# Two gate-weight instructions of VectorE moved, two TensorE steps exchanged, two expert products in plain fp32

## The chip, the cores and the metric
One Trainium2 chip, all 8 cores, each with its own 16 of the 128 batches. The metric is the device time of the slowest core in microseconds (us). TensorE is PE in the profile (its weight loads PEld), VectorE is DVE, ScalarE is ACT, GpSimd is POOL, SyncE is SP.

## The reference
A block of gated cross attention and a mixture of experts, on x of 128 x 64 x 128 in fp32:

```python
x = x + tanh(g_xattn) * attention(layernorm(x), ctx)      # 16 heads of 8, softmax
h = layernorm(x)
router_logits = h @ gate_w.T                              # 16 experts
_, sel = top_k(router_logits + expert_bias, 4)
rw = softmax(router_logits at sel)                        # gate weights, 0 elsewhere
routed = sum over e: g[:, e:e+1] * (silu(h @ w1[e].T) * (h @ w3[e].T) @ w2[e].T)
shared = silu(h @ sw1.T) * (h @ sw3.T) @ sw2.T
x = x + tanh(g_ffn) * (shared + routed)
```

Each core has 1024 tokens; every expert is computed for every token and weighted by its gate (zero for 12 of 16).

## The kernel before
Each core's 1024 tokens lie in four quarters of 256. The attention works quarter by quarter; the experts work on two chunks of 512 tokens, each with 17 steps (16 experts and the shared one), so f runs from 0 to 33. In chunk 0 the shared one comes first (f = 0), in chunk 1 last (f = 33).

One list, ORDER (lines 67 to 111), sets the order of all steps. Each engine walks through the whole list and issues its own part of each step, so that an engine's queue is in the order of the list, and the engines meet through semaphores alone. A step that an engine has no part in costs it nothing.

The steps of the attention: scores n (16 matmuls a pair of batches at a time, line 544) fill one of two PSUM banks, max n on DVE (line 933) reduces it and frees the bank. neg n (lines 939 and 941) turns a quarter's maxima into two fp16 terms, maxT n transposes them on PE (550), ACT copies them (690) and issues the DMA that puts them as rows under q_diag (353). st n computes the transposed scores (561), ACT takes exponentials twice (696 to fp32, 698 to fp16), POOL subtracts (1055), pv multiplies by v (580 to 582), norm divides (946, 952). diag n builds the block-diagonal queries of quarter n from q_stack (DVE, line 907, for n of 0 and 1; ACT, line 684, for 2 and 3); it waits for the queries' way through DRAM (SP, lines 398 and 407). v_split splits v into high and low fp16 (ACT 653, POOL 1042).

After the attention ln2 normalises (ACT 704), x2T transposes on PE (588), ACT writes the high part (709), and x2_rest on DVE the low one (969). Products of the experts' first layer run as three fp32r matmuls of rounded high and low parts: `up(f, which)`, lines 484 to 486, 512 columns each, up1 for w1 and up3 for w3. Both up and logits wait for the low part of both quarters of the chunk.

The router's logits use gate weights that are split in the same way: gate_terms (lines 922 and 924) rounds the 16 columns and subtracts. Both are DVE instructions, and DVE alone has a part in this step. PE's step logits (598, 599) waits for them by c_gate. The router is a chain of short DVE instructions (806 to 844) with an exponential on ACT in between (714, step gexp), for which ACT loads a table. From the gates come gate_b, the gates of an expert spread over 128 partitions, for the first eight experts of chunk 0 by PE and ACT (spread, 611 and 729), for the others by DMA through DRAM (SP, 420 and 432).

For each f: up1, silu on ACT (734), up3, the product with silu on DVE (982, hid), the product with the gate on POOL (1072, gated_hid), and down, which adds to the chunk's output in PSUM. Down has two forms (lines 460 to 471). For `split(f)`, ACT rounds gated_hid (746), DVE subtracts (991), and PE runs three fp32r matmuls (465 to 467); otherwise PE takes gated_hid and the weights w2_s in plain fp32 (470), one instruction that the profile shows as two matmul records:

```python
            return SPLIT <= f < LAST          # split(f): 9 <= f < 33
```

w_rest n (POOL, 1049) writes the low parts of the weights w1 and w3, w2_split those of w2. y (ACT 755) scales the chunk's sum, out transposes it (627), adds x1 (997) and SP stores it.

Of the kernel before, what the change touches and what calls it, by code (L numbers as in the profile page):

```python
# [53 lines left out]
SPLIT = 9  # L54
# [16 lines left out]
    ("v_split", 0), ("max", 0), ("q_slow", 1), ("scores", 2), ("max", 1), ("scores", 3), ("q_rest", 1),  # L71
    ("k_slow", 1), ("max", 2), ("q_slow", 2), ("max", 3), ("k_rest", 1), ("neg", 0), ("maxT", 0), ("v", 2),
    ("q_rest", 2), ("v_sum", 2), ("k_slow", 2), ("q_stack", 1), ("v_split", 1), ("v_split", 2), ("k_stack", 1),
    ("k_rest", 2), ("diag", 1), ("q_stack", 2), ("k_stack", 2), ("router", 0, 6), ("max", 4), ("max", 5),
    ("ones", 0), ("w_rest", 0), ("st", 0), ("st", 1), ("st", 2), ("st", 3), ("scores", 4), ("scores", 5),
    ("w_high", 0), ("scores", 6), ("w_high", 1), ("scores", 7), ("max", 6), ("max", 7), ("diag", 2),
    ("neg", 1), ("maxT", 1), ("pv", 0), ("pv", 1), ("scores", 8), ("w_rest", 1), ("pv", 2), ("w_high", 2),
# [1 line left out]
    ("st", 7), ("norm", 0), ("max", 9), ("max", 10), ("scores", 11), ("pv", 3), ("max", 11), ("pv", 4),  # L79
    ("pv", 5), ("norm", 1), ("diag", 3), ("norm", 2), ("pv", 6), ("neg", 2), ("pv", 7), ("scores", 12),  # L80
    ("norm", 3), ("ln2_stats", 0), ("ln2_stats", 1), ("maxT", 2), ("scores", 13), ("max", 12), ("scores", 14),
    ("max", 13), ("ln2_scale", 0), ("gate_terms", 0), ("scores", 15), ("w_rest", 2), ("max", 14),
    ("ln2_scale", 1), ("x2T", 0), ("max", 15), ("x2T", 1), ("x2_rest", 0), ("st", 8), ("st", 9), ("neg", 3),
    ("x2_rest", 1), ("logits", 0), ("up1", 0), ("router", 0, 0), ("up1", 1), ("maxT", 3), ("router", 0, 1),
    ("router", 0, 2), ("router", 0, 3), ("router", 0, 4), ("router", 0, 5), ("up3", 0), ("pv", 8), ("pv", 9),
# [22 lines left out]
    ("down", 25), ("down", 26), ("split", 29), ("split", 30), ("split", 31), ("up1", 33), ("down", 27),  # L108
    ("down", 28), ("split", 32), ("up3", 33), ("down", 29), ("down", 30), ("down", 31), ("down", 32),
    ("down", 33), ("out", 0), ("y", 1), ("out", 1),  # L110
]

# [12 lines left out]
def build(nc, x, ctxT, mask, pack_a, pack_b, w1T, w2T, w3T, out):  # L125
    with ExitStack() as ctx:
        def sb(name, shape, dt=F32):
            return ctx.enter_context(nc.sbuf_tensor(name, shape, dt))
# [46 lines left out]
        q_stack = sb("q_stack", [KROWS, GROUPS, TOKENS], F16)  # L175
# [31 lines left out]
        with ExitStack() as attention:  # L207

            def attention_sb(name, shape, dt):
                return attention.enter_context(nc.sbuf_tensor(name, shape, dt))  # L210

            k_stack = attention_sb("k_stack", [KROWS, GROUPS, TOKENS], F16)
# [70 lines left out]
        LAST = STEPS * len(CHUNKS) - 1  # L283
# [33 lines left out]

        def split(f):

            return SPLIT <= f < LAST  # L320

        def gated_ready(eng, f):

# [117 lines left out]
        def _(pe):  # L441
# [10 lines left out]
            def down(f):  # L452

                c, s = divmod(f, STEPS)
                w = expert(f) + 1
                if s == 0:
                    take(Y[c], y_c, 2 * c + 2)
                if f == 0:
                    pe.wait_ge(d_w2, 16)
                if split(f):  # L460

                    pe.wait_ge(w2_lo, len(PIECES))
                    pe.wait_ge(u_lo, f - SPLIT + 1)
                    dst, hi, lo = bank[Y[c]][:, 0:CH], gated_h[f % ROUNDED], gated_l[f % ROUNDED]
                    pe.matmul(dst, w2_h[:, w, :], hi[:, :], start=(s == 0), stop=False)  # L465
                    pe.matmul(dst, w2_l[:, w, :], hi[:, :], start=False, stop=False)  # L466
                    pe.matmul(dst, w2_h[:, w, :], lo[:, :], start=False, stop=(s == STEPS - 1)).then_inc(w2_mm, 1)  # L467
                    return
                gated_ready(pe, f)
                pe.matmul(bank[Y[c]][:, 0:CH], w2_s[:, w, :], gated_hid[f % GATED][:, :], start=(s == 0),  # L470
                          stop=(s == STEPS - 1)).then_inc(w2_mm, 1)
# [159 lines left out]
        def _(act):  # L631
# [6 lines left out]
            for step, n, *more in schedule():  # L638
# [102 lines left out]
                if step == "split":  # L741

                    gated_ready(act, n)
                    after(act, w2_mm, n - ROUNDED + 1 if split(n - ROUNDED) else 0)
                    act.wait_ge(pv_mm, 2 * TILES)
                    act.activation(gated_h[n % ROUNDED][:, :], gated_hid[n % GATED][:, :], ACT.Copy).then_inc(u_hi, 1)  # L746
# [386 lines left out]
```

## Time and profile before

| | |
|---|---|
| device time, median of 3 runs | 161.28 us (160.75 to 161.52) |
| span of the profiled execution, slowest core (core 4) | 160.2 us |
| time around that span, against the three runs | 0.6 to 1.3 us |
| spans of the 8 cores | 157.1 to 160.2 us |
| PE busy | 124.7 us (78%), 787 matmuls |
| DVE busy | 114.9 us (72%) |
| ACT busy | 93.5 us (58%) |
| POOL busy | 94.2 us (59%) |
| chain that ended last | PE 53%, DVE 20%, DMA 8%, ACT 8%, issue 4%, SP's queue 4% |

The profiled execution's own device time is not listed apart from the three runs; its span is what the rows below belong to. All rows give microseconds from the start of the span. In the chain, each piece runs up to the start of the next one. A matmul's record is longer than its spacing from the next, for matmuls are pipelined. "[idle before <-X]" is the time for which the engine waited ahead of the instruction, and whose end it waited for.

### The profile page before, as it was taken

The page shows a single profiled execution, that of the slowest core. Times are in us where ns is not written, and L with a number is a line of the kernel's source. Part 1 is how long each engine was busy: PE and PEld are TensorE (multiplying, and loading weights), DVE is VectorE, ACT ScalarE, POOL GpSimd, SP SyncE. Part 2 cuts the span into 40 slices and gives each one's busy share as a digit, 9 for nine tenths or more (in the row PEclk, how much of TensorE's full clock was granted, in tenths as well). Part 3 has the DMA queues.
Part 4 walks back from the last instruction along what each step waited for, and adds up shares of the span by engine and source line. Part 5 has one row for each costly group of instructions (what it writes and reads, how often), then busy time and mean ns, then how long its engine had stood idle before and what let it go on. Part 6 is the DMA issues. An engine that isn't in the chain of part 4 may idle for free.

```text
span 160.2 us, 2612 instructions; the slowest of 8 cores (157.1 to 160.2 us)
## 1 busy us (share of the span) xinstructions
PE 124.7 (78%) x787; PEld 89.1 (56%) x787; DVE 114.9 (72%) x282; ACT 93.5 (58%) x170; POOL 94.2 (59%) x92
## 2 busy tenths in 40 slices
PE   5229479425277264998999999899899999999992
PEld 2027365104254252854776776667688788688661
DVE  0467976467472999464676479949998978799953
ACT  3007433695979952969998352586457165575611
POOL 8922030268958684507999983493658596567700
PEclk9999955975555555559999999999999999999999
DMA  4992902458007000000000299835999999100004
GB/s 122 197 294 59 332 11 66 113 132 172 17 6 274 8 4 0 6 4 0 12 2 0 35 114 156 144 87 82 118 97 168 183 148 230 27 0 2 0 4 131
DMA packets 10623, 14.25 MB, mean 89 GB/s; under 512 B 1098, under 2 KB 6218, under 8 KB 10482
## 3 DMA queue, kind: packets, MB, share of 16 engines
q1 hardware_dynamic: 10058, 13.27, 41.2%
q10 hardware_dynamic: 552, 0.82, 1.8%
q8 instruction: 7, 0.11, 0.3%
q14 instruction: 6, 0.05, 0.1%
HBM read 12.64 MB, written 1.38 MB: 88 GB/s over the span
## 4 chain that ended last, share of the span: by engine, by line
PE 53%; DVE 20%; DMA 8%; ACT 8%; issue 4%; SPq 4%; ACTq 0%; DVEq 0%
PE bank L484 10%; PE bank L486 9%; PE bank L485 9%; PE bank L470 5%; DMA x_s<-in_x 4%; DVE gated_l L991 4%; DMA q_stack<-q_scr 4%; ACT q_diag L684 3%; PE bank L465 3%; SPq L407 2%; PE bank L466 2%; PE bank L467 2%; DVE hid L982 2%; PE bank L561 2%; DVE row_max L933 2%
## 5 line engine op out<-in xcount | busy, mean ns | idle before, releaser
L1072 POOL TENSOR_TENSOR gated_hid<-hid,gate_b 128x512 f32<-128x512 f32 x32 | 44.9, 1423 | 20.6 <-DVE hid L982 16.3
L734 ACT ACTIVATE silu<-bank 128x512 f32<-128x512 f32 x34 | 20.2, 598 | 21.9 <-PE bank L486 14.0
L484 PE MATMUL bank<-x_h,w_h 128*128 128x512 f32 x68 | 30.0, 442 | 0.7 <-DVE hid L982 0.7
L991 DVE TENSOR_TENSOR gated_l<-gated_hid,gated_h 128x512 fp32r<-128x512 f32 x24 | 28.5, 1231 | 1.0 <-ACT gated_h L746 0.9
L486 PE MATMUL bank<-x_l,w_h 128*128 128x512 f32 x68 | 27.6, 406 | 0.0
L485 PE MATMUL bank<-x_h,w_l 128*128 128x512 f32 x68 | 27.5, 405 | 0.0
L982 DVE TENSOR_TENSOR hid<-silu,bank 128x512 f32<-128x512 f32 x32 | 21.1, 681 | 6.0 <-ACT silu L734 2.5
L1055 POOL TENSOR_TENSOR probs_l<-probs,probs_h 128x512 f16<-128x512 f32 x16 | 18.1, 1158 | 11.7 <-ACT probs_h L698 11.5
L746 ACT ACTIVATE gated_h<-gated_hid 128x512 fp32r<-128x512 f32 x24 | 14.2, 627 | 5.6 <-POOL gated_hid L1072 2.6
L484 PEld LDWEIGHTS bank<-x_h,w_h 128*128 128x128 f32 x68 | 13.2, 194 | 6.0 <-issue 3.3
L544 PE MATMUL bank<-k_stack,q_diag 98*128 98x64 f16 x128 | 9.1, 240 | 8.3 <-DVE q_diag L907 3.4
L933 DVE TENSOR_REDUCE row_max<-bank 128x8 f32<-128x512 f32 x16 | 10.4, 684 | 6.5 <-PE bank L544 6.4
L485 PEld LDWEIGHTS bank<-x_h,w_l 128*128 128x128 f32 x68 | 13.2, 195 | 3.2 <-issue 0.7
L486 PEld LDWEIGHTS bank<-x_l,w_h 128*128 128x128 f32 x68 | 13.2, 194 | 3.2
L1042 POOL TENSOR_TENSOR v_l<-v_s,v_h 64x256 f16<-64x256 f32 (+1 forms) x6 | 5.0, 829 | 15.8 <-ACT v_h L653 15.5
L561 PE MATMUL bank<-q_diag,k_stack 100*64 100x256 f16 x64 | 7.4, 348 | 8.8 <-ACT probs_h L698 5.4
L544 PEld LDWEIGHTS bank<-k_stack,q_diag 98*128 98x128 f16 x128 | 7.3, 127 | 10.7 <-DVE q_diag L907 4.1
L1049 POOL TENSOR_TENSOR w_l<-gate_b,w_h 128x640 fp32r<-128x640 f32 (+2 forms) x8 | 10.6, 1341 | 2.1 <-ACT w_h L667 2.1
L696 ACT ACTIVATE probs<-bank 128x512 f32<-128x512 f32 x16 | 9.8, 611 | 2.9 <-PE bank L561 2.8
L561 PEld LDWEIGHTS bank<-q_diag,k_stack 100*64 100x64 f16 x64 | 3.5, 131 | 12.8 <-issue 10.5
L465 PE MATMUL bank<-gated_h,w_h 128*128 128x512 f32 x24 | 9.6, 401 | 1.2 <-DVE gated_l L991 1.1
L470 PE MATMUL bank<-gated_hid,w_s 128*128 128x512 f32 x20 | 10.0, 597 | 0.0
(129 smaller groups left out, 254.2 us busy)
## 6 DMA issues: line engine op xcount, KB each, us to landing
gate_b<-gate_scr SPq DMA_DIRECT2D x4, 1024.0 KB, 18.4
gate_b<-gate_scr SPq DMA_DIRECT2D x2, 768.0 KB, 17.2
w_s<-in_w2T SPq DMA_DIRECT2D x1, 1088.0 KB, 6.4
gate_b<-in_w1T SPq DMA_DIRECT2D x2, 320.0 KB, 5.3
gate_b<-in_w3T SPq DMA_DIRECT2D x2, 320.0 KB, 6.0
gate_b<-gate_scr SPq DMA_DIRECT2D x1, 512.0 KB, 7.0
out_dram<-x_s SPq DMA_DIRECT2D x4, 128.0 KB, 1.9
pack_b_s<-in_pack_b ACTq DMA_DIRECT2D x1, 478.0 KB, 7.5
```

The lines of the kernel that those rows point to most:

```text
L465: pe.matmul(dst, w2_h[:, w, :], hi[:, :], start=(s == 0), stop=False)
L470: pe.matmul(bank[Y[c]][:, 0:CH], w2_s[:, w, :], gated_hid[f % GATED][:, :], start=(s == 0), stop=(s == STEPS - 1)).then_inc(w2_mm, 1)
L484: pe.matmul(dst[:, :], hi[:, w, :], x2_h[:, at], start=True, stop=False)
L485: pe.matmul(dst[:, :], lo[:, w, :], x2_h[:, at], start=False, stop=False)
L486: pe.matmul(dst[:, :], hi[:, w, :], x2_l[:, at], start=False, stop=True).then_inc(done, 1)
L544: last = pe.matmul(dst[:, at:at + SEQ], q_diag[0:SROWS, n % (2 * QB), g, 2 * jp:2 * jp + 2, :], k_stack[0:SROWS, g, n * SEQ:(n + 1) * SEQ] ...
L734: act.activation(silu[n % 2][:, :], bank[h_bank(n, 0)][:, :], ACT.Silu).then_inc(f_silu, 1)
L746: act.activation(gated_h[n % ROUNDED][:, :], gated_hid[n % GATED][:, :], ACT.Copy).then_inc(u_hi, 1)
L982: dve.tensor_tensor(dst[:, :], silu[n % 2][:, :], bank[h_bank(n, 1)][:, :], ALU.mult).then_inc(f_hid, 1)
L991: dve.tensor_tensor(gated_l[n % ROUNDED][:, :], gated_hid[n % GATED][:, :], gated_h[n % ROUNDED][:, :].bitcast(F32), ALU.subtract).then_in ...
L1055: pool.tensor_tensor(prob_l[n % RING][:, :], prob[n % RING][:, :], prob_h[n % RING][:, :], ALU.subtract).then_inc(p_lo, 1)
L1072: pool.tensor_tensor(gated_hid[n % GATED][:, :], hid[n % 2][:, :], gate_b[:, e, :], ALU.mult).then_inc(f_gated, 1)
```

## The change
The step gate_terms goes from between ln2_scale 0 and scores 15 to between k_rest 2 and diag 1. up1 0 goes ahead of logits 0. The steps split 31 and split 32 are dropped, and split(f) now ends at 30, so that down 31 and down 32 take the plain fp32 form.

```diff
-    ("k_rest", 2), ("diag", 1), ("q_stack", 2), ("k_stack", 2), ("router", 0, 6), ("max", 4), ("max", 5),
+    ("k_rest", 2), ("gate_terms", 0), ("diag", 1), ("q_stack", 2), ("k_stack", 2), ("router", 0, 6), ("max", 4), ("max", 5),
...
-    ("max", 13), ("ln2_scale", 0), ("gate_terms", 0), ("scores", 15), ("w_rest", 2), ("max", 14),
+    ("max", 13), ("ln2_scale", 0), ("scores", 15), ("w_rest", 2), ("max", 14),
     ("ln2_scale", 1), ("x2T", 0), ("max", 15), ("x2T", 1), ("x2_rest", 0), ("st", 8), ("st", 9), ("neg", 3),
-    ("x2_rest", 1), ("logits", 0), ("up1", 0), ("router", 0, 0), ("up1", 1), ("maxT", 3), ("router", 0, 1),
+    ("x2_rest", 1), ("up1", 0), ("logits", 0), ("router", 0, 0), ("up1", 1), ("maxT", 3), ("router", 0, 1),
...
-    ("down", 25), ("down", 26), ("split", 29), ("split", 30), ("split", 31), ("up1", 33), ("down", 27),
-    ("down", 28), ("split", 32), ("up3", 33), ("down", 29), ("down", 30), ("down", 31), ("down", 32),
+    ("down", 25), ("down", 26), ("split", 29), ("split", 30), ("up1", 33), ("down", 27),
+    ("down", 28), ("up3", 33), ("down", 29), ("down", 30), ("down", 31), ("down", 32),
...
-            return SPLIT <= f < LAST
+            return SPLIT <= f < LAST - 2
```

## Rows read from the trace of the kernel before

**Rows 1.** Span and mean granted clock of the slowest core.
```profile
core 4: 160.2 us, clock 0.861
```

**Rows 2.** Core 4, stages: length, busy PE, PEld, DVE, ACT, POOL, clock, DMA share, GB/s.
```profile
66.00:77.00 11.00, 10.20 (x91) 6.51 (x92) 7.02 (x37) 9.14 (x16) 5.19 (x6) 0.74 0.01 2
147.00:155.00 8.00, 7.49 (x32) 5.63 (x31) 7.08 (x8) 3.02 (x5) 3.51 (x3) 1.00 0.01 2
```

**Rows 3.** Chain that ended last, 59 to 68 us: start, length, what.
```profile
59.20 1.21 DVE gate_hl L922
60.43 1.45 DVE gate_hl L924
...
66.10 0.63 PE bank L484
...
67.58 0.43 PE bank L484
```

**Rows 4.** Timeline of all engines, 58 to 65 us: start, length, engine, line, operation.
```profile
58.75 1.18 PE L544 MATMUL bank<-k_stack,q_diag 98*128 98x64 f16 x16 [1.27 <-DVE row_max L933]
58.82 3.04 POOL L1049 TENSOR_TENSOR w_l<-gate_b,w_h 128x640 fp32r<-128x640 f32 x2
60.45 0.81 ACT L709 ACTIVATE x_h<-bank 128x256 fp32r<-128x256 f32 x2 [0.61 <-PE bank L588]
62.41 0.68 DVE L933 TENSOR_REDUCE row_max<-bank 128x8 f32<-128x512 f32 x1
63.23 1.06 PE L561 MATMUL bank<-q_diag,k_stack 100*64 100x256 f16 x8 [2.39 <-DVE row_max L933]
63.34 0.17 DVE L939 TENSOR_SCALAR neg_max<-row_max 128x32 f16<-128x32 f32 x1
63.54 0.19 DVE L941 SCALAR_TENSOR_TENSOR neg_max<-row_max,neg_max 128x32 f16<-128x32 f32 x1
63.65 0.42 DVE L969 TENSOR_TENSOR x_l<-bank,x_h 128x256 fp32r<-128x256 f32 x1
64.22 0.40 PE L598 MATMUL bank<-gate_hl,x_h 128*128 128x32 f32 x1
```

**Rows 5.** Timeline, 38 to 43 us, POOL and DVE.
```profile
38.68 4.49 POOL L1055 TENSOR_TENSOR probs_l<-probs,probs_h 128x512 f16<-128x512 f32 x4
...
40.23 0.74 DVE L939 TENSOR_SCALAR neg_max<-row_max 128x32 f16<-128x32 f32 x1
41.01 1.09 DVE L941 SCALAR_TENSOR_TENSOR neg_max<-row_max,neg_max 128x32 f16<-128x32 f32 x1
```

**Rows 6.** Timeline at the new place, POOL and DVE; then the chain there.
```profile
30.82 3.87 POOL L1042 TENSOR_TENSOR v_l<-v_s,v_h 64x256 f16<-64x256 f32 x4 [7.00 <-ACT v_h L653]
...
33.52 2.63 DVE L907 TENSOR_SCALAR q_diag<-q_stack,pack_b_s 98x1024 f16<-98x1024 f16 x4 [2.82 <-DMA q_stack<-q_scr]
...
33.57 6.28 DMA q_stack<-q_scr
```

**Rows 7.** Timeline of DVE and ACT around the router's exponentials, 69 to 72 us.
```profile
69.58 0.22 DVE L828 SCALAR_TENSOR_TENSOR shifted<-masked,top 128x64 f32<-128x64 f32 x1
...
70.25 1.28 ACT L714 ACT_TABLE_LOAD   x1 [0.60 <-ACT maxT_s L690]
```

**Rows 8.** Tail: timeline of POOL, DVE and PE from 148 us, and the chain's last product.
```profile
148.73 3.00 POOL L1072 TENSOR_TENSOR gated_hid<-hid,gate_b 128x512 f32<-128x512 f32 x2 [1.22 <-DVE hid L982]
...
150.50 1.78 DVE L991 TENSOR_TENSOR gated_l<-gated_hid,gated_h 128x512 fp32r<-128x512 f32 x1
...
152.43 0.47 PE L465 MATMUL bank<-gated_h,w_h 128*128 128x512 f32 x1 [0.51 <-DVE gated_l L991]
...
154.74 0.86 PE bank L470 x2
```

**Rows 9.** PE by microsecond: busy, clock, DMA share, GB/s (core 4, then core 7).
```profile
71.00:72.00 1.00, 1.00 (x22) 0.60 0.06 13
...
67.00:68.00 1.00, 1.00 (x19) 0.99 0.00 0
```

## The prediction
> **What bounds the kernel now.** I looked first at the spans of the cores: core 4 is the slowest [rows 1]. The sums below are for core 4. Its span of 160.2 us lies 1.1 us under the 161.28 us median of the three timed runs; I take that 1.1 us as work around the span that the change does not touch, and apply the difference to the median. Busy time by stage [rows 2] shows two stretches with little air: from 66 to 77 us PE is busy 10.2 of 11 us, with a granted clock that averages 0.74, and from 147 to 155 us PE and DVE are both busy over 7 of 8 us. Then the chain that ended last, read around the edited steps [rows 3]: the two instructions of the gate split stand in it one after the other, from 59.20 to 61.88 us. That is 2.7 us for 16 columns, and it is what the change can win. Between 66 us and the tail the chain is mostly PE at its work, so an earlier start there moves all that follows.
>
> **Part 1, the gate split moved.** At its old place DVE runs maximum 12 and 13, then the split, then maximum 14 and 15, x2_rest 0, neg 3, x2_rest 1; PE waits for the last of these before it goes on [rows 4]. Without the split the next thing that is late must be found, so I rebuild the stretch from the rows of [rows 4]:
> - The 16 matmuls of scores 14 and 15 run from 58.75 to 59.93 us; the first eight, half of 1.18, are done by 59.36. Maximum 14 starts there (0.68 us), maximum 15 follows scores 15 and ends at about 60.68 (before: 63.09).
> - ACT's two copies of the transposed x2, 0.81 us together, end at 60.86 and 61.26. x2_rest 0 (0.42 us) then runs from 60.9 to 61.3: now ACT is late, not DVE.
> - neg 3 took 0.17 and 0.19 us when POOL was idle. At 61.25 us POOL is still in its second w_l subtraction, which ends at 61.86. How much that costs is seen in an earlier neg [rows 5]: with POOL in its four probs_l subtractions (4.49 us from 38.68, so ends near 39.8, 40.9, 42.05, 43.2), the same two instructions took 0.74 and 1.09 us and ended at 40.97 and 42.10, each where a POOL instruction ended. The gate split shows the same (ends 60.40 and 61.88; POOL's ends 60.35 and 61.86). So I let neg 3's first instruction end at 61.9, the second at 62.15 and x2_rest 1 at 62.47.
> - Before, x2_rest 1 ended at 64.07. The gain is 1.6 us. If POOL did not hold neg 3, x2_rest 1 would end near 62.0 (gain 2.1 us); no more than the split's own 2.7 us can come. From below: if everything that now fits together had one more wait of a POOL instruction's length, 1.53 us, almost nothing would be left (0.1 us).
> The Trainium skill, SBUF — State Buffer, section Who interferes with whom, says that a VectorE instruction in a two-port mode or with two SBUF inputs is blocked for the whole of a GpSimd instruction that reads SBUF, while one with at most one SBUF input is not. By that rule neg 3 is held and the sum stays at 1.6 us; without it, 2.1 us.
>
> At the new place DVE waits 2.82 us for the second quarter's queries, until 33.52 us, while POOL runs four v_l subtractions of 0.83 us from 30.82 [rows 6]. The split starts at 30.7; at worst each of its two instructions is held by one of them: 0.2 + 0.2 us free, about 1.9 us held. Both fit into 2.82 us, so I cost them at nothing. Without that cover diag 1 starts up to 2 us late; that too would be mostly hidden, for the chain at this point is the transfer of q_stack for the later quarters, on its way until 39.85 [rows 6]. POOL could be held by at most 0.2 us, and it has idle time behind v_l. No DMA and no issue moves: the step has instructions on DVE alone, and its weights are there long before.
>
> **Part 2, up1 0 ahead of the logits.** On PE two blocks change places: the logits (64.22 to 66.10, 1.88 us) and up1 0 (66.10 to 67.58, 1.48 us) [rows 3, 4]. Both wait for x2_rest 1, so the block as a whole is neither longer nor earlier; what comes after it (up1 1, maxT 3) keeps its place. What gets later is the router on DVE, by 1.48 us against everything else. Its last link before the exponentials ended at 69.80, whereas ACT could start them only at 71.53, behind maxT 3, a DMA issue and a table load of 1.28 us that began at 70.25 [rows 7]. With the shift of 1.6 the router's last link comes at 69.80 - 1.6 + 1.48 = 69.7 and ACT is ready for it at 69.9. It fits by 0.2 us. One router instruction may also gain or lose a hold by POOL. I take 0, and bound it at +0.5 and -0.2. Silu 0 gets its input earlier, which nobody waits for: DVE uses it only with up3 0.
>
> **Part 3, two experts in plain fp32.** Down 31 and 32 use two fp32 matmul records of 0.43 us each, 0.86, as down 33 does, in place of three of 0.23 [rows 8]. Two downs: 2 x 0.17 = 0.34 us more PE time at the very end. Taken away are two ACT copies and two DVE subtractions. Do they matter? PE's only wait in the tail is down 30, which starts at 152.43, behind gated_l 30, a subtraction of 1.78 us from 150.50 to 152.28. It lies under POOL's last two multiplications (148.73 to 151.73), which stay. The subtractions of 31 and 32 come behind it and are done while PE works at down 30 and 31. So PE waits as long as before, and the net is +0.34 us. Lower bound: the wait of 0.5 us before down 30 goes too, net -0.2. Upper: down 33 is not late, as its product is at most where it was, so nothing is added.
>
> **Sum.** -1.6 + 0 + 0.34 = -1.26 us: span 158.9, time 161.28 - 1.26 = 160.0 us, or 0.8% less. About 0.5%, 0.8 us, is what a measurement of this kernel can tell from no change.
>
> **The rivals.**
> (a) The front gives more. neg 3 is not held and the clock comes earlier too: -2.1 - 0.3 + 0.34 = -2.1, or 159.2 us. Against it stand the two held instructions of [rows 5].
> (b) The shift is partly lost at PE's clock. Its granted clock rises in core 4 within the slice 71 to 72 us (mean 0.60), after PE had worked without a break since 63.23; in core 7 it was up (0.99) in the slice 67 to 68 [rows 9]. So the rise is not at one fixed place of the program's work, and the slowest core had it late. In the changed kernel PE runs st 8 and 9 from 60.9 to 61.9, then waits 0.7 us for x2_rest 1. If the rise stays at 71.8 where a rigid shift would put it at 70.2, PE runs 1.6 us more at 1.2 instead of 2.4 GHz, which is 0.8 us of work late; ACT's queue of exponentials hides little of it. Loss 0.7: time 160.7 us, no change by the bound. The Trainium skill, TensorE: Matmul & The Clock Gate, Part 1, says that the gate's window runs free, so that the same program warms up at different points; by that rule the rise is not tied to my shift.
> (c) The tail gains. With fewer DVE instructions the wait before down 30 goes: 161.28 - 1.6 - 0.2 = 159.5 us. Against it: gated_l 30 is ahead of those removed.
> (d) Slower. The wait of 0.7 us between st 9 and up1 0 costs the clock much more: the rise comes only at 78 us. That is 7.8 us behind the shifted one, so 3.9 us of PE work come late, less the idle time of about 0.9 us that PE has from 66 to 77 [rows 2]: +3.0, or 161.28 - 1.26 + 3.0 = 163.0 us. The gain is eaten up where the rise is 3 us later than it was (twice 1.26 + 0.9, less the 1.6 of the shift, is 2.7). Against it: from 147 to 155 us PE also waits 0.5 us once, and the clock is 1.00 throughout [rows 2, 8].
> (e) The change does not do what it says: the split still stands in the way, because diag 1's queries land early. Then the DVE work moves by its own length to a place off the chain, and only the 0.34 us of the tail and a part of the front are seen. The waits of [rows 6] speak against it. It is in (b)'s share.
>
> **How the numbers follow.** Forecast 0.50, (a) 0.14, (b) with (e) 0.23, (c) 0.07, (d) 0.06. The forecast's own spread is 0.6 us, for the slowest core need not be the same one: a fifth of it falls within 0.5%. Faster: 0.40 + 0.14 + 0.03 + 0.07 = 0.64; same: 0.10 + 0.19 = 0.29; slower: 0.06 and 0.01 of (b), 0.07. The range goes from (a) with its spread, 158.9, to beyond (b), 161.1; it leaves (d) out.
>
> **What would show it.** DVE's wait near 31 us falls from 2.8 to 0.9 to 2.4 us with the split in it; the two maxima 14 and 15 follow 12 and 13 at once; neg 3's first instruction lasts 0.6 us; st 8 starts 2.3 us earlier but up1 0 only 1.6 us before the old logits; a new PE wait of 0.7 us lies between. The exponentials of the router follow the table load with no wait. In the tail the wait before down 30 remains 0.5 us and down 31 to 33 take 0.86 us each. I am wrong if neg 3 takes 0.2 us, if the granted clock rises no earlier than before, or if down 30 starts with no wait.

## The result and the profile after

Against the kernel before, the changed kernel takes 0.9935 of the time (95% interval 0.9917 to 0.9954). Of 161.28 us that is 1.05 us less (0.7 to 1.3), or 160.2 us, where 160.0 was forecast. Now and then an execution of any of these kernels is some per cent longer, with a lower clock on one die; such executions are left out of this ratio and of all below.

The slowest core of the profiled execution is core 5 now. Its maxima 12 and 13 start at 57.91 us, to the hundredth where they started in core 4 of the kernel before, so the two timelines can be laid on each other without a shift. First the new place of the gate split, DVE and POOL (timeline: start, length, engine, line, operation, wait ahead):

```profile
29.82 0.75 DVE L895 SCALAR_TENSOR_TENSOR k_hl<-bank,pack_b_s,k_hl 128x512 f16<-128x512 f32 x1 [0.71 <-ACT k_hl L674]
30.49 0.17 DVE L922 CAST gate_hl<-pack_b_s 128x16 fp32r<-128x16 f32 x1
30.69 0.18 DVE L924 TENSOR_TENSOR gate_hl<-pack_b_s,gate_hl 128x16 fp32r<-128x16 f32 x1
33.47 2.61 DVE L907 TENSOR_SCALAR q_diag<-q_stack,pack_b_s 98x1024 f16<-98x1024 f16 x4 [2.60 <-DMA q_stack<-q_scr]
...
30.69 3.92 POOL L1042 TENSOR_TENSOR v_l<-v_s,v_h 64x256 f16<-64x256 f32 x4 [6.40 <-ACT v_h L653]
```

The two instructions that took 1.28 and 1.45 us at the old place take 0.17 and 0.18 here: the first starts 0.2 us ahead of POOL's subtractions, the second together with them. DVE still waits 2.60 us for its queries behind them [rows 6]. Then the stretch that the split has left, in the same core:

```profile
57.91 1.29 DVE L933 TENSOR_REDUCE row_max<-bank 128x8 f32<-128x512 f32 x2
59.37 1.29 DVE L933 TENSOR_REDUCE row_max<-bank 128x8 f32<-128x512 f32 x2 [0.17 <-PE bank L544]
60.86 0.42 DVE L969 TENSOR_TENSOR x_l<-bank,x_h 128x256 fp32r<-128x256 f32 x1 [0.20 <-ACT x_h L709]
61.20 0.70 DVE L939 TENSOR_SCALAR neg_max<-row_max 128x32 f16<-128x32 f32 x1
61.94 0.19 DVE L941 SCALAR_TENSOR_TENSOR neg_max<-row_max,neg_max 128x32 f16<-128x32 f32 x1
62.05 0.42 DVE L969 TENSOR_TENSOR x_l<-bank,x_h 128x256 fp32r<-128x256 f32 x1
...
58.82 3.04 POOL L1049 TENSOR_TENSOR w_l<-gate_b,w_h 128x640 fp32r<-128x640 f32 x2
...
60.81 1.07 PE L561 MATMUL bank<-q_diag,k_stack 100*64 100x256 f16 x8
62.52 0.80 PE L484 MATMUL bank<-x_h,w_h 128*128 128x512 f32 x1 [0.65 <-DVE x_l L969]
```

x2_rest 1 ends at 62.47 instead of 64.07 [rows 4]. ACT is late before x2_rest 0; neg 3's first instruction is held until 61.90, while POOL's second w_l ends at 61.86. PE waits 0.65 us between st 9 and up1 0. The exponentials, again without a wait behind the table load:

```profile
68.42 0.23 DVE L828 SCALAR_TENSOR_TENSOR shifted<-masked,top 128x64 f32<-128x64 f32 x1
...
68.55 1.28 ACT L714 ACT_TABLE_LOAD   x1 [0.60 <-ACT maxT_s L690]
69.84 0.26 ACT L714 ACTIVATE gexp<-shifted 128x64 f32<-128x64 f32 x1
```

The table load starts 1.70 us sooner than in [rows 7]. The router's last link is ready at 68.65, 1.2 us before ACT. One of its links had been long before, in core 4, under POOL's subtraction, and is short now, in core 5:

```profile
66.46 0.96 DVE L809 TENSOR_TENSOR biased<-lg,pack_b_s 128x64 f32<-128x64 f32 x1
66.04 0.23 DVE L809 TENSOR_TENSOR biased<-lg,pack_b_s 128x64 f32<-128x64 f32 x1
```

Then PE by microsecond (length, busy, clock, DMA share, GB/s), and the tail:

```profile
70.00:71.00 1.00, 1.00 (x9) 0.50 0.00 0
71.00:72.00 1.00, 1.00 (x4) 0.91 0.00 0
```

```profile
149.28 1.79 DVE gated_l L991
151.07 0.14 issue
151.20 0.47 PE bank L465
151.67 0.23 PE bank L466
151.91 0.24 PE bank L467
152.14 2.58 PE bank L470 x6
154.72 0.23 PE bank L627 x2
```

The clock rises at 71.2, 0.6 us sooner than in [rows 9], although everything PE does there is 1.7 us sooner. That compares one core with one core; as a mean of the 8 cores the rise comes only 0.2 us sooner (the table below). In the tail (the chain) gated_l 30 still takes 1.79 us under POOL's multiplications, down 30 starts right behind it, and three plain fp32 products take 2.58 us, 0.86 each.

### The profile page after: what moved, and what is told of

It reads as the page before. It is cut to its first block, busy times and chain, and to the rows that moved or that the text cites. A ratio compares the mean times of both kernels' runs of the same rounds, so it can differ in the third digit from the quotient of the medians.

```text
span 159.3 us, 2600 instructions; the slowest of 8 cores (155.3 to 159.3 us)
## 1 busy us (share of the span) xinstructions
PE 125.8 (79%) x785; PEld 88.5 (56%) x785; DVE 111.3 (70%) x280; ACT 92.8 (58%) x168; POOL 94.3 (59%) x92
## 4 chain that ended last, share of the span: by engine, by line
PE 44%; DVE 25%; ACT 9%; DMA 8%; issue 7%; SPq 4%; ACTq 0%; DVEq 0%
PE bank L484 8%; PE bank L486 7%; PE bank L485 7%; DVE gated_l L991 6%; DMA x_s<-in_x 4%; PE bank L470 4%; DMA q_stack<-q_scr 4%; DVE hid L982 4%; ACT q_diag L684 3%; SPq L407 2%; PE bank L500 2%; PE bank L465 2%; DVE x L952 2%; DVE row_max L933 2%; PE bank L466 2%
## 5 line engine op out<-in xcount | busy, mean ns | idle before, releaser
L991 DVE TENSOR_TENSOR gated_l<-gated_hid,gated_h 128x512 fp32r<-128x512 f32 x22 | 27.0, 1268 | 1.1 <-ACT gated_h L746 1.1
L1055 POOL TENSOR_TENSOR probs_l<-probs,probs_h 128x512 f16<-128x512 f32 x16 | 18.1, 1157 | 10.3 <-ACT probs_h L698 10.0
L746 ACT ACTIVATE gated_h<-gated_hid 128x512 fp32r<-128x512 f32 x22 | 13.0, 627 | 3.9 <-PE bank L467 1.5
L933 DVE TENSOR_REDUCE row_max<-bank 128x8 f32<-128x512 f32 x16 | 10.4, 686 | 6.8 <-PE bank L544 6.7
L486 PEld LDWEIGHTS bank<-x_l,w_h 128*128 128x128 f32 x68 | 13.2, 194 | 3.2
L485 PEld LDWEIGHTS bank<-x_h,w_l 128*128 128x128 f32 x68 | 13.2, 195 | 3.1 <-issue 0.7
L544 PE MATMUL bank<-k_stack,q_diag 98*128 98x64 f16 x128 | 8.6, 230 | 7.8 <-ACT q_diag L684 3.1
L544 PEld LDWEIGHTS bank<-k_stack,q_diag 98*128 98x128 f16 x128 | 6.7, 120 | 10.3 <-ACT q_diag L684 3.4
L470 PE MATMUL bank<-gated_hid,w_s 128*128 128x512 f32 x24 | 12.0, 607 | 0.0
L1049 POOL TENSOR_TENSOR w_l<-gate_b,w_h 128x640 fp32r<-128x640 f32 (+2 forms) x8 | 10.6, 1342 | 2.0 <-ACT w_h L667 2.0
L698 ACT ACTIVATE probs_h<-bank 128x512 f16<-128x512 f32 x16 | 9.8, 611 | 0.2 <-PE bank L582 0.2
L465 PE MATMUL bank<-gated_h,w_h 128*128 128x512 f32 x22 | 8.9, 403 | 1.2 <-DVE gated_l L991 1.1
```

The source lines that it names most:

```text
L485: pe.matmul(dst[:, :], lo[:, w, :], x2_h[:, at], start=False, stop=False)
L486: pe.matmul(dst[:, :], hi[:, w, :], x2_l[:, at], start=False, stop=True).then_inc(done, 1)
L544: last = pe.matmul(dst[:, at:at + SEQ], q_diag[0:SROWS, n % (2 * QB), g, 2 * jp:2 * jp + 2, :], k_stack[0:SROWS, g, n * SEQ:(n + 1) * SEQ] ...
L933: dve.tensor_reduce(row_max[:, n, :, :], bank[W[n % 2]].rearrange("p (g a n) -> p g a n", g=GROUPS, a=2), AX_X, ALU.max).then_inc(s_max, 1)
L991: dve.tensor_tensor(gated_l[n % ROUNDED][:, :], gated_hid[n % GATED][:, :], gated_h[n % ROUNDED][:, :].bitcast(F32), ALU.subtract).then_in ...
L1055: pool.tensor_tensor(prob_l[n % RING][:, :], prob[n % RING][:, :], prob_h[n % RING][:, :], ALU.subtract).then_inc(p_lo, 1)
```

## The experiments

Every kernel ran on all 8 cores. Ratios are to the kernel before on the same chip, with their 95% intervals. The slowest core changes from run to run, so the place of a difference is read from means over the 8 cores of one profiled execution of each kernel. They are worked out from the timelines of all cores as differences between the starts of the same instructions: from scores 14 (line 544, the pair that waits for a maximum) to the router's exponentials (gexp); from there to the next silu table load, behind which the experts run; from there to the first output transpose; and the sum of the three, called the way below. "Clock" is from scores 14 to the rise of PE's clock, mean and least to most of the 8 cores, from half-microsecond slices. All in us.

| kernel | to gexp | to table load | to output | sum | clock | ratio |
|---|---|---|---|---|---|---|
| before | 12.79 | 7.42 | 76.17 | 96.38 | 12.3 (10.7 to 13.3) | 1 |
| changed | 11.08 | 7.79 | 76.42 | 95.29 | 12.1 (10.4 to 13.3) | 0.9935 |
| e1_move | 11.13 | 7.32 | 76.07 | 94.53 | 10.1 (9.3 to 11.2) | 0.9891 |
| e2_up1 | 12.79 | 7.70 | 76.13 | 96.62 | 13.6 (12.1 to 15.0) | 1.0037 |
| e3_tail | 12.78 | 7.37 | 76.50 | 96.65 | 11.5 (10.4 to 13.2) | 1.0042 |
| e4_move_up1 | 11.07 | 7.74 | 76.12 | 94.93 | 12.0 (10.5 to 13.3) | 0.9919 |
| e5_neg | 10.39 | 7.34 | 76.23 | 93.96 | 9.3 (7.7 to 10.6) | 0.9870 |
| e6_pool | 10.62 | 7.36 | 76.06 | 94.03 | 9.6 (7.8 to 10.9) | 0.9871 |
| e7_only30 | 11.13 | 7.33 | 75.53 | 93.98 | 10.3 (8.8 to 10.8) | 0.9870 |
| e8_up1_up1 | 11.07 | 8.42 | 76.64 | 96.13 | 12.2 (6.9 to 15.3) | 1.0022 |
| e9_all | 10.39 | 7.35 | 75.51 | 93.25 | 9.5 (8.7 to 10.5) | 0.9830 |
| e10_all_up1 | 10.09 | 7.50 | 75.47 | 93.05 | 9.0 (4.0 to 12.2) | 0.9891 |

How well these columns repeat is seen in kernels that have the same code up to there. To the table load: 7.42 and 7.37 (before, e3_tail), 7.32 and 7.33 (e1_move, e7_only30), 7.79 and 7.74 (changed, e4_move_up1). The clock: 12.3 and 11.5, 10.1 and 10.3, 12.1 and 12.0. So 0.1 us of the middle part can be read, but not 0.8 us of the clock between two kernels alone. The ratios' intervals are 0.4 to 0.8% wide, and those of two changed kernels often overlap; where they do, it is the way that tells them apart.

**One part at a time.** e1_move:

```diff
-    ("k_rest", 2), ("diag", 1),
+    ("k_rest", 2), ("gate_terms", 0), ("diag", 1),
-    ("ln2_scale", 0), ("gate_terms", 0), ("scores", 15),
+    ("ln2_scale", 0), ("scores", 15),
```

> The gate split alone is moved; logits stay ahead of up1 0 and the tail stays in fp32r. Theory (the front is worth 1.6 us, of which the later rise of PE's clock takes back some 0.3): 1.3 us less than before, ratio 0.992. x2_rest 1 ends 1.6 us sooner against maximum 13, the router's exponentials start 1.6 to 1.7 us sooner against the same maximum, down 30's wait stays 0.5 us. Rival (the measured gain came from the exchange of up1 0 and logits or from the tail): no change, 0.998 to 1.002.

Measured 0.9891 (0.9851 to 0.9932). The way to the exponentials is 1.66 us shorter, as expected; nothing is taken back behind them: the clock rises 2.2 us sooner (1.4 against e3_tail, whose front is that of the kernel before), so about with the shift, and the sum is 1.85 us shorter. So along the way the move alone gives more than the whole change (the two ratios' intervals overlap), and the loss of 0.3 us that the expectation put down to the clock does not belong to it.

e2_up1:

```diff
-    ("x2_rest", 1), ("logits", 0), ("up1", 0),
+    ("x2_rest", 1), ("up1", 0), ("logits", 0),
```

> up1 0 ahead of the logits alone; the gate split stays at its old place. Theory: both steps wait for the same x2_rest 1, and the router has over 1.1 us of slack against ACT's table load, so nothing: ratio 0.999 to 1.001, exponentials of the router within 0.1 us of where they were against maximum 13. Rival (the exchange is a part of the gain, as silu 0 and the table load come sooner): 0.5 us less, 0.997. Rival on the other side (the router gets 1.5 us later and pulls the gates along): 0.5 us or more longer.

Measured 1.0037 (1.0010 to 1.0063): longer, as the second rival had it, but not in its way. The exponentials of the router start where they did (12.79). What is later is the clock, by 1.3 us (2.1 against e3_tail), and with it the step from the exponentials to the next table load, 7.70 instead of 7.42.

e3_tail:

```diff
-    ("split", 29), ("split", 30), ("split", 31), ("up1", 33), ("down", 27),
-    ("down", 28), ("split", 32), ("up3", 33),
+    ("split", 29), ("split", 30), ("up1", 33), ("down", 27),
+    ("down", 28), ("up3", 33),
...
-            return SPLIT <= f < LAST
+            return SPLIT <= f < LAST - 2
```

> Down 31 and 32 in plain fp32 alone, their two ACT copies and two DVE subtractions dropped. Theory: the wait before down 30 stays 0.5 us, from the start of down 30 to the first output transpose it is 3.35 instead of 3.01 us; 0.34 us longer, ratio 1.002. Rival (DVE bounds the tail, so dropping 1.3 us of its work shortens the way): the wait goes, 0.2 us or more less, ratio 0.999 or lower.

Measured 1.0042 (1.0020 to 1.0064), or 0.3 to 1.0 us longer; the last part of the way is 0.33 us longer, as expected. The 0.3 us lie at the lower end of the interval. In all 8 cores the wait before down 30 stays 0.5 us and its start lies 3.34 or 3.35 us ahead of the first output transpose, against 3.00 to 3.02 before. DVE does not bound this tail.

e4_move_up1 has the edits of e1_move and e2_up1.

> The changed kernel with the tail as before (all downs up to 32 in fp32r). Theory: the 0.34 us of the tail come back: 1.3 to 1.4 us less than before, ratio 0.991 to 0.992, 3.01 us from down 30 to the first output transpose. Rival (the tail in plain fp32 was part of the gain): longer than the changed kernel, ratio 0.9945 or higher.

Measured 0.9919 (0.9886 to 0.9953). The last part is 76.12, against 76.42 in the changed kernel, so the tail's 0.3 us come back. Against e1_move it is the exchange that costs: 0.42 us from the exponentials to the table load, with the clock 1.8 us later; the sum is 0.40 us longer. The two ratios alone would not show it, for their intervals overlap.

Whether it is the clock that costs this, or the order itself, can be read core by core. Here are two cores of the changed kernel, core 6 and then core 2: the router's exponentials, the next table load, and PE's slice in which the clock rose.

```profile
68.45 0.26 ACT L714 ACTIVATE gexp<-shifted 128x64 f32<-128x64 f32 x1
75.77 1.28 ACT L734 ACT_TABLE_LOAD   x1
67.00:68.00 1.00, 1.00 (x23) 0.62 0.03 7
...
68.22 0.26 ACT L714 ACTIVATE gexp<-shifted 128x64 f32<-128x64 f32 x1
76.43 1.28 ACT L734 ACT_TABLE_LOAD   x1
70.00:71.00 1.00, 1.00 (x8) 0.78 0.00 0
```

In core 6 the clock is up 0.7 us ahead of the exponentials and the table load follows them after 7.32 us; in core 2 it rises 2.2 us behind them, and it is 8.21 us. The other cores fit: in the changed kernel three cores have the rise 0.3 to 0.7 us ahead and take 7.32 to 7.38, five have it 1.3 to 2.2 us behind and take 7.78 to 8.21. In the kernel before, with the logits first, it lay between 2.1 us ahead and 0.5 us behind, and the time is 7.28 to 7.62; in e1_move between 1.8 ahead and 0.1 behind, with 7.28 to 7.50. At the same place of the rise both orders take about the same time, so the exchange costs what the later clock costs.

**Who held the gate split.** e6_pool leaves it where it was and moves POOL's subtraction:

```diff
-    ("scores", 15), ("w_rest", 2), ("max", 14),
+    ("scores", 15), ("max", 14),
-    ("x2_rest", 1), ("logits", 0),
+    ("x2_rest", 1), ("w_rest", 2), ("logits", 0),
```

> The kernel before with the gate split at its old place; only POOL's w_rest 2 goes from ahead of maximum 14 to behind x2_rest 1. Theory (the split took 2.7 us because POOL was in w_rest 2): at the same place its two instructions take 0.2 us each, neg 3's too, and x2_rest 1 ends 2 us sooner against maximum 13: 1.7 to 2.2 us less than before, ratio 0.986 to 0.990. Rival (two small instructions with fp32r output take 1.3 us each by themselves): no change, 0.999 or more. Price that may come with it: the router's links are held by w_rest 2 at its new place, at most 3 us in an idle time of 2.7 us.

Measured 0.9871 (0.9838 to 0.9903). Its timeline, core 5, DVE and then POOL:

```profile
58.10 1.29 DVE L933 TENSOR_REDUCE row_max<-bank 128x8 f32<-128x512 f32 x2
59.30 0.16 DVE L922 CAST gate_hl<-pack_b_s 128x16 fp32r<-128x16 f32 x1
59.50 0.17 DVE L924 TENSOR_TENSOR gate_hl<-pack_b_s,gate_hl 128x16 fp32r<-128x16 f32 x1
59.59 1.28 DVE L933 TENSOR_REDUCE row_max<-bank 128x8 f32<-128x512 f32 x2
61.05 0.42 DVE L969 TENSOR_TENSOR x_l<-bank,x_h 128x256 fp32r<-128x256 f32 x1 [0.17 <-ACT x_h L709]
61.39 0.17 DVE L939 TENSOR_SCALAR neg_max<-row_max 128x32 f16<-128x32 f32 x1
...
62.86 2.27 POOL L1055 TENSOR_TENSOR probs_l<-probs,probs_h 128x512 f16<-128x512 f32 x2 [3.81 <-ACT probs_h L698]
65.09 3.08 POOL L1049 TENSOR_TENSOR w_l<-gate_b,w_h 128x640 fp32r<-128x640 f32 x2
```

At its old place, between the same two maxima, the split takes 0.33 us once POOL is idle. So all but 0.3 of its 2.7 us were POOL's. The Trainium skill, SBUF — State Buffer, section Who interferes with whom, says that a VectorE instruction with two SBUF inputs contends with a GpSimd instruction that reads SBUF, and that a cast can; the trace agrees: 1.28 and 1.45 us against 0.16 and 0.17. The price that the expectation named came too: under POOL's subtraction at its new place two links of the router (lines 816 and 823) took 0.98 and 0.79 us instead of 0.17 and 0.20, but the last link was still ready 0.5 us ahead of the exponentials.

e5_neg takes e1_move and

```diff
-    ("st", 8), ("st", 9), ("neg", 3),
-    ("x2_rest", 1), ("logits", 0),
+    ("st", 8), ("st", 9),
+    ("x2_rest", 1), ("neg", 3), ("logits", 0),
```

> e1_move (gate split moved, logits first, tail in fp32r), and neg 3 goes behind x2_rest 1 on DVE. Theory (POOL's w_l subtraction holds neg 3 for 0.5 us, and x2_rest 1, which reads PSUM and one SBUF operand, is not held): x2_rest 1 follows x2_rest 0 at once and ends near 61.7 us in the time of core 4 of before, 0.75 us sooner than in e1_move; PE's wait between st 9 and the logits falls from 0.7 us to under 0.2; the clock's rise and the router's exponentials come 0.6 us sooner. 0.6 us less than e1_move, ratio to before 0.985 to 0.987. Rival (every DVE instruction in this stretch is held alike): x2_rest 1 is the one that takes 0.7 us, no gain over e1_move, 0.989 to 0.991.

Measured 0.9870 (0.9834 to 0.9905). Core 1, where the maxima 12 and 13 start at 56.04:

```profile
56.95 3.04 POOL L1049 TENSOR_TENSOR w_l<-gate_b,w_h 128x640 fp32r<-128x640 f32 x2
...
59.00 0.85 DVE L969 TENSOR_TENSOR x_l<-bank,x_h 128x256 fp32r<-128x256 f32 x2 [0.20 <-ACT x_h L709]
...
59.77 0.26 DVE L939 TENSOR_SCALAR neg_max<-row_max 128x32 f16<-128x32 f32 x1
59.99 0.36 PE L598 MATMUL bank<-gate_hl,x_h 128*128 128x32 f32 x1
```

Both x2_rest run back to back in 0.85 us under POOL's subtraction, which ends at 59.99: with one operand in PSUM they are not held, and neg 3 is, to 60.03. The exponentials come 0.74 us sooner than in e1_move; the sum is 0.57 us shorter.

**The tail.** e7_only30 is e1_move with only down 30 in plain fp32:

```diff
-    ("split", 29), ("split", 30), ("split", 31),
+    ("split", 29), ("split", 31),
...
-            return SPLIT <= f < LAST
+            return SPLIT <= f < LAST and f != 30
```

and the two waits that count splits, `u_lo` on PE and `u_hi` on DVE, count them by this function.

> e1_move with another tail: only down 30 in plain fp32, down 31 and 32 in fp32r. Theory (PE's wait in the tail is for gated_l 30 alone, which POOL's last two multiplications hold): down 30 follows down 29 at once, the wait of 0.5 us goes, down 30 costs 0.17 us more, gated_l 31 and 32 come in time: 0.3 us less than e1_move, ratio to before 0.986 to 0.988. Rival (the wait moves on to down 31, since then gated_l 31 is held the same way): as e1_move or up to 0.2 us longer.

Measured 0.9870 (0.9828 to 0.9912). PE in its tail (core 2; lines are 4 further on in this kernel, so L474 is the plain fp32 product of down 30, L471 the last fp32r one of down 29 and L469 the first of down 31):

```profile
149.00 0.39 PE L471 MATMUL bank<-gated_l,w_h 128*128 128x512 f32 x1
149.23 1.02 PE L474 MATMUL bank<-gated_hid,w_s 128*128 128x512 f32 x2
149.91 0.57 PE L469 MATMUL bank<-gated_h,w_h 128*128 128x512 f32 x1
150.32 0.39 PE L470 MATMUL bank<-gated_h,w_l 128*128 128x512 f32 x1
```

Down 30 follows down 29 with no wait, and nothing waits behind it. The last part of the way is 75.53, 0.54 us less than e1_move's 76.07, where 0.3 was expected. The same plain form that costs 0.34 us at the two products behind the wait gives 0.5 at the one that had to wait.

**What moves the clock.** e8_up1_up1, from the changed kernel:

```diff
-    ("up1", 0), ("logits", 0), ("router", 0, 0), ("up1", 1),
+    ("up1", 0), ("up1", 1), ("logits", 0), ("router", 0, 0),
```

> The changed kernel with up1 1 ahead of the logits too (up1 0, up1 1, logits, maxT 3). So far the rise of PE's clock came about 5 us behind the end of the logits in all six kernels, whether one up1 stood ahead of them or none. Theory (the rise goes by what follows the logits, which keep PE in small matmuls): logits end 1.3 us later, the rise comes 1.3 us later against st 8 than in the changed kernel, some 11 instead of 10 us; time 0.2 to 0.5 us above the changed kernel, ratio to before 0.995 to 0.998. Rival (the rise goes by the start of PE's work and the chip's phase): the mean rise against st 8 stays near that of the changed kernel or comes back to 8 us, ratio 0.9935 or less.

Measured 1.0022 (0.9993 to 1.0051), slower than the changed kernel by more than expected, and the cores fall into two groups. In six, the clock rises 12.4 to 15.3 us behind scores 14, mostly later than in the changed kernel. In cores 1 and 2 it rose early, in the logits behind the second up1, and fell again. Core 1, by microsecond:

```profile
65.00:66.00 1.00, 0.99 (x9) 0.86 0.00 0
66.00:67.00 1.00, 0.53 (x3) 1.00 0.00 0
...
72.00:73.00 1.00, 0.30 (x2) 0.55 0.00 0
73.00:74.00 1.00, 0.83 (x7) 0.50 0.00 0
...
78.00:79.00 1.00, 1.00 (x5) 0.54 0.00 0
```

From 72.1 to 78.9 it ran at 1.2 GHz again. Ahead of the fall PE had waited 0.5 us for the router's first link before maxT 3, at 66.5, and 1.1 us for down 0's input, at 69.8. The first of these waits is new in this kernel and stands in all 8 cores, since maxT 3 writes the bank of the logits right behind them; so e8_up1_up1 changes more than the order of the products, and its part in the time is not separated. The exchange makes the rise later in most cores, as the theory had it, but a fixed distance to the end of the logits is not a rule.

e9_all joins the edits of e5_neg and e7_only30; e10_all_up1 has up1 0 ahead of the logits besides.

> All that helped, in one kernel: gate split moved, logits first, neg 3 behind x2_rest 1, only down 30 in plain fp32. Theory (the terms add up, as they lie at different places): 1.85 us of the move, 0.55 of neg 3 and 0.55 of the tail by their way from scores 14 to the first output transpose, so about 2.9 us less than before, ratio 0.981 to 0.984. Rival (the terms overlap, for the gates' transfers through DRAM or POOL become the bound): as e5_neg or e7_only30, 0.987.

> e9_all with up1 0 ahead of the logits. Here PE hardly waits between st 9 and what follows, so the wait can't be what delays the clock. Theory (the exchange delays the clock's rise by itself, as the long matmuls after the logits begin 1.3 us later): the rise comes 1.2 to 2 us later against scores 14 than in e9_all, the router's exponentials start at the same time, 0.3 to 0.5 us longer, ratio to before 0.983 to 0.987. Rival (it was the wait between st 9 and up1 0 that delayed the rise): same rise and same time as e9_all.

e9_all: 0.9830 (0.9794 to 0.9866), 2.7 us less than before and the lowest ratio of all kernels here. Along the way the terms add up: sum 3.13 us shorter, against 1.85 + 0.57 + 0.55 = 2.97.

e10_all_up1: 0.9891 (0.9854 to 0.9929), about 1 us longer than e9_all by the ratios, whose intervals overlap a little, though PE does not wait between st 9 and up1 0. The rival had the same rise and the same time; the rise differs. But the theory did not come out either: behind scores 14 the clock rose at 4.0 and 4.3 us in two cores, while up1 0 ran, and stayed up, and at 9.9 to 12.2 in six, against 8.7 to 10.5 in all eight of e9_all. So the six have it 1.1 us later on average with no wait ahead, and the mean of all eight is 0.5 us sooner, not 1.2 to 2 us later. The mean way is 0.2 us shorter than e9_all's, and the longest, with the clock at 12.2, is 93.7 us against 93.6: this execution by itself is no longer than that of e9_all. The loss is in the spread between cores. Over the executions that the ratios rest on, the mean span of the 8 cores is 155.4 us in both kernels, while the slowest core averages 157.3 us here and 156.6 in e9_all. The metric is the slowest core.

## Why the prediction was right, and where it was not

- **Part 1** was right in its mechanism and in where it ends: x2_rest 1 at 62.47, neg 3 held to 61.90, ACT late before x2_rest 0, all as written down. The exponentials came 1.66 to 1.71 us sooner. As a term of the time it was sized a little small: 1.6 against 1.85 us along the way in e1_move. Of the rest, 0.10 is between the exponentials and the table load: the clock's rise is 1.0 us ahead of the exponentials in the mean there, 0.5 us before. The other 0.10 is behind it, and no more than what kernels with the same tail differ by (76.06 to 76.23). At the new place I had allowed up to 1.9 us for being held, and so a wait of 0.9 to 2.4 us behind the split; the split was not held, took 0.35, and the wait is 2.60.
- **Part 2** is the step that failed. I took 0 and looked for its price on the router. The router had slack, 1.2 us in place of the 0.2 us that I gave it: L809, 0.96 us under POOL's subtraction before, takes 0.23 when POOL is idle, and the router's first link starts at 65.71, where the sum has 66.14 - 1.6 + 1.48 = 66.02. The price lies at PE's clock, which I did not connect with the exchange: 0.40 us along the way between e1_move and e4_move_up1, and 1.0037 for the exchange alone, the one ratio whose interval shows it by itself. The pair e10_all_up1 and e9_all loses as well, but by the spread of the rise, not by its mean. It was inside my bound of +0.5, with another cause.
- **Part 3**: +0.34 us was forecast, and the last part of the way is 0.33 us longer in e3_tail and 0.30 between e4_move_up1 and the changed kernel. The wait before down 30 stayed, 0.49 us. Rival (c) falls. Its lower bound was sound as a thought: the wait can be had, but at down 30, not at 31 and 32.
- **The sum** of -1.26 us was so close to -1.05 in part by luck, because two terms erred against each other. Step by step along the way, from the kernel before over e1_move and e4_move_up1 to the changed one, it is -1.85 + 0.40 + 0.36 = -1.09. The work around the span, taken as 1.1 us, is 1.8 to 1.9 us in the paired executions, before and after the change alike, so it drops out.
- **Rival (b)** is in part what happened: the rise at 71.2 us where a rigid shift has 70.2. That the rise came before 71.8 was a sign of the forecast, and it was met by 0.6 us in the slowest core and by 0.2 us on average. (b)'s reason, the wait, was wrong: the wait of 0.7 us is in e1_move too, and there the clock rises 1.4 to 2.2 us sooner than before, about with the shift. The Trainium skill, TensorE: Matmul & The Clock Gate, Part 1, says that the gate's window runs free and puts the scatter of the rise that comes of it at 500 ns either way. The trace agrees that it scatters, and by more: 10.4 to 13.3 us behind scores 14 between the cores of one execution. The difference between the orders comes on top of that. (a) did not come: neg 3 was held. Nor did (e): DVE still waits 2.60 us for diag 1's queries behind the split. (d), whose idle time from 66 to 77 us is 0.8 and not 0.9 us by [rows 2], was seen in no core of the changed kernel. Cores 1 and 2 of e8_up1_up1 came to its end, a clock that is low until 78.9 us in core 1, by another way: an early rise and a fall.

What stays open is how the order of long and short matmuls sets the rise. Shown is that the later clock is what costs; that with the exchange the mean rise is 1.3 to 2.1 us later without the move of the split (e2_up1) and 1.7 to 2.0 us later with it (e4_move_up1, changed); and that it spreads over the cores in e8_up1_up1 and e10_all_up1, where the mean is not later. Why one or two up1 in front sometimes raise it at once was not settled.

## What to carry to other kernels

Where a tiny instruction of VectorE takes over a microsecond, look at what GpSimd does at that moment: here most of the time was not its own, and moving either of the two freed it (2.7 us became 0.35 or 0.33). A step is not free to exchange with its neighbour because both wait for the same thing; the granted clock behind them has to be compared over all cores, since the slowest one is the metric. Before an operation is made cheaper on an engine, find the instance that somebody waits for: one product in plain fp32 at the wait gave 0.5 us, two behind it cost 0.34.

## What the runs showed of the hardware that was not expected

With the same work on PE, putting one up1 (three matmuls of 512 columns) ahead of the logits (32 and 16 columns) moved the rise of the granted clock by 1.3 us (e2_up1 against before) and 1.8 us (e4_move_up1 against e1_move) on average. In e10_all_up1, where PE has no wait ahead of it, the clock rose 4.0 and 4.3 us behind scores 14 in two cores and stayed up. With two up1 in front (e8_up1_up1) it rose after about 7 us in two cores and fell back to 1.2 GHz, in core 1 from 72.1 to 78.9 us. A fall back is not bound to that order: one core each of e3_tail, e5_neg and e7_only30 has one too, at 17.2, 14.5 and 15.6 us behind scores 14. Held instructions are shown as busy by the profile: the split counts as 2.73 us of DVE's busy time before and as 0.35 after, for the same 16 columns, so a busy share of DVE next to a busy POOL overstates DVE's work.
